# Graph network on one core: one-hots from a constant PSUM bank, distances and weighed products in PSUM

**Profile.** One profiled execution on the slowest core, in us unless ns is written; L12 is line 12 of the kernel. 1 busy time (PEld: TensorE's weight loads), 2 busy tenths in 40 slices (PEclk: granted clock), 3 DMA queues, 4 the chain that ended last, 5 costly groups with the idle time before them and its releaser, 6 DMA issues. The chain is left out here.

```text
span 14505.6 us, 217117 instructions
## 1 busy us (share of the span) xinstructions
PE 6101.2 (42%) x41742; PEld 4794.2 (33%) x41743; DVE 4404.3 (30%) x18474; ACT 3763.8 (26%) x13496; POOL 9272.0 (64%) x8348
## 2 busy tenths in 40 slices
PE   4444444444555555552333333233333333333333
PEld 2222122123444444442333333233333333333333
DVE  4444444445444444443111111211111111111111
ACT  2444444443222222221111111111111111111111
POOL 5555555555888888884666666566666666666665
DMA  4333333334455555542111111111111111111111
GB/s 115 101 102 100 97 96 95 94 96 66 62 61 61 61 61 62 61 61 47 16 16 16 16 16 16 20 16 16 16 16 16 16 22 16 16 16 16 16 16 21
DMA packets 805018, 671.16 MB, mean 46 GB/s; under 512 B 417876, under 2 KB 663828, under 8 KB 802727
## 3 DMA queue, kind: packets, MB, share of 16 engines
q0 software_dynamic: 452736, 234.14, 14.8%
q1 hardware_dynamic: 349659, 430.53, 11.3%
q10 hardware_dynamic: 2588, 6.12, 0.1%
HBM read 562.94 MB, written 107.13 MB: 46 GB/s over the span
## 5 line engine op out<-in xcount | busy, mean ns | idle before, releaser
L725 POOL DMA_INDIRECT table<-table,idx x4992 | 4900.3, 982 | 3003.1 <-issue 1544.4
L801 PE MATMUL psum_acc<-table 128*128 128x48 f32 (+1 forms) x12288 | 2854.8, 416 | 5083.8 <-DVE acc L765 2683.5
L801 PEld LDWEIGHTS psum_acc<-table 128*128 128x128 f32 x12288 | 2697.3, 329 | 5241.3 <-issue 5241.3
L1071 POOL DMA_INDIRECT sums<-rows,idx x1664 | 2620.6, 1575 | 577.2 <-issue 435.1
L504 POOL DMA_INDIRECT rows<-table,idx x1668 | 1689.8, 1013 | 1593.6 <-ACT idx L554 1109.8
L775 DVE TENSOR_TENSOR table<-iota,dstf 128x512 f32 x1536 | 1063.9, 693 | 2852.3 <-remote 1462.0
L732 ACT CAST idx<-srow 128x4 int32 (+1 forms) x1266 | 243.2, 193 | 6337.6 <-DVEq L783 4122.5
L765 DVE TENSOR_TENSOR acc<-acc,psum_acc x1539 | 311.8, 203 | 3547.7 <-remote 2403.7
L693 PE MATMUL psum_acc<-parts,onehot 128*128 128x48 bf16 x6144 | 338.4, 215 | 1633.2 <-DVE onehot L637 1504.7
L992 PE MATMUL psum_exp<-table,onet 128*128 x6144 | 431.8, 219 | 1384.6 <-DVE onet L915 1141.0
L743 ACT ACTIVATE table<-table,w 128x48 f32<-128x48 f32 x3328 | 840.9, 323 | 12.0 <-DMA table<-table,idx 12.0
(11 more groups left out here) (183 smaller groups left out, 7772.8 us busy)
## 6 DMA issues: line engine op xcount, KB each, us to landing
drow<-rows_dram SPq DMA_DIRECT2D x832, 128.0 KB
lrow<-in_logit_rows SPq DMA_DIRECT2D x416, 256.0 KB
table<-table,idx POOLq DMA_INDIRECT x4992
srcrow<-rows_dram SPq DMA_DIRECT2D x416, 128.0 KB
hid_dram<-hid SPq DMA_DIRECT2D x416, 96.0 KB
hid<-hid_dram SPq DMA_DIRECT2D x416, 96.0 KB
rows<-table,idx POOLq DMA_INDIRECT x1668
sums<-rows,idx POOLq DMA_INDIRECT x1664
```

What stands on the lines that cost most here:

```text
L725: pool.indirect_dma_start(out=ring[:, u, 0:cols], out_offset=None, in_=src_table, in_offset=bass.IndirectOffsetOnAxis(ap=idx[:, u:u + 1], ...
L801: last = nc.tensor.matmul(psum_acc[:, ds(win & 1, 1), 0:cols].rearrange("p r c -> p (r c)"), hot[:, j % 2, u, :], ring[:, j * G + u, 0:col ...
L1071: pool.indirect_dma_start(out=sums[c], out_offset=bass.IndirectOffsetOnAxis(ap=idx[:, slot:slot + 1], axis=0), in_=rows[:, slot, 0:CS], in ...
```

**Timings so far.**

| | before |
|---|---|
| measured time, median of 3 | 12131.9 us (12123.6 to 12135.7) |
| span of the profiled execution | 14505.6 us |
| busy, TensorE matmul | 6101.2 us (42%) |
| busy, VectorE | 4404.3 us (30%) |
| busy, ScalarE | 3763.8 us (26%) |
| busy, GpSimd | 9272.0 us (64%) |

**Reference program.**

```python
h = jnp.maximum(_layernorm(x), 0.0)
msgs = h[src] * edge_weight[:, None]                       # layer 0
x = x + jax.ops.segment_sum(msgs, dst, num_segments=N)
...
gate = silu(edge_attr @ W1.T + b1) @ W2.T + b2             # layer 1
adapt_logit = sum(emb[z[src]] * (emb[z[dst]] @ adaptW.T))
...
seg_max = jax.ops.segment_max(e[:, 0], dst, num_segments=N)   # layer 2
```

**Change tried.** A constant is kept in a PSUM bank: `step[p, n] = n - p`. The first pass's one-hot, once `iota == dst` from two SBUF inputs, becomes `(step + node) == dst`, where `node[p, k] = 128 k + p`, in a three-operand instruction that reads `step` from PSUM. The distances `pen` and the weighed products `prod` of the first pass are written to the two PSUM banks `psum_comb`, which only layer 1 used; `prod` has one buffer there instead of two. To free a bank for the constant, `psum_acc` has one bank, and the light passes accumulate in the two banks of the MLP instead.

```diff
-        pen = scratch[:, 0:GW]
...
-        psum_acc = ctx.enter_context(nc.psum_tensor("psum_acc", [P, 2, 512], f32))
+        psum_acc = ctx.enter_context(nc.psum_tensor("psum_acc", [P, 1, 512], f32))
+        psum_step = ps("psum_step", [P, 512])
+        step = psum_step[:, 0:P]
...
-        psum_mlp = [ps(f"psum_mlp{r}", [P, 512]) for r in range(2)]
+        psum_pair = ctx.enter_context(nc.psum_tensor("psum_pair", [P, 2, 512], f32))
+        psum_mlp = [psum_pair[:, r, :] for r in range(2)]
...
+                link(nv.tensor_scalar(step, iota[:, 0:P], node[:, 0:1], None, ALU.subtract))
...
+            pen = psum_comb[0][:, :]
+            prod = psum_comb[1][:, 0:G * C].rearrange("p (u c) -> p u c", u=G)
...
-                        nc.scalar.copy(parts[:, par, :, 0, 0:cols], prod[:, par, :, 0:cols]).then_inc(s_part0, 1)
+                        nc.scalar.copy(parts[:, par, :, 0, 0:cols], prod[:, :, 0:cols]).then_inc(s_part0, 1)
...
-                            last = nc.scalar.activation(prod[:, j % 2, u, 0:cols], rows[:, j % RING * G + u, 0:cols], ACT.Copy,
+                            last = nc.scalar.activation(prod[:, u, 0:cols], rows[:, j % RING * G + u, 0:cols], ACT.Copy,
...
-                        nv.tensor_tensor(rest[:, :, 0:cols], prod[:, par, :, 0:cols], parts[:, par, :, 0, 0:cols], ALU.subtract).then_inc(s_rest, 1)
+                        nv.tensor_tensor(rest[:, :, 0:cols], prod[:, :, 0:cols], parts[:, par, :, 0, 0:cols], ALU.subtract).then_inc(s_rest, 1)
...
-                                nv.tensor_tensor(onehot[:, :, :], iota[:, ds(k * P, P)].unsqueeze(1).to_broadcast([P, G, P]),
-                                                 dstf[:, ds(i * U + j * G, G)].unsqueeze(2).to_broadcast([P, G, P]),
-                                                 ALU.is_equal).then_inc(s_hot, 1)
+                                nv.scalar_tensor_tensor(out=onehot[:, :, :], in0=step.unsqueeze(1).to_broadcast([P, G, P]),
+                                                        scalar=node[:, ds(k, 1)],
+                                                        in1=dstf[:, ds(i * U + j * G, G)].unsqueeze(2).to_broadcast([P, G, P]),
+                                                        op0=ALU.add, op1=ALU.is_equal).then_inc(s_hot, 1)
```

More of the change, by code:

```diff
@@ L751, in _ @@
                     nv.memset(acc_flat, 0.0).then_inc(s_clear, 1)
-                    nv.memset(psum_acc[:, :, 0:CS], 0.0).then_inc(s_clear, 1)
+                    nv.memset(psum_pair[:, :, 0:CS], 0.0).then_inc(s_clear, 1)
                     dve.wait_ge(s_clear, 2)
@@ L765, in keep @@
                         nv.tensor_tensor(block_acc, block_acc,
-                                         psum_acc[:, ds((win + 1) & 1, 1), 0:cols].rearrange("p r c -> p (r c)"), ALU.add).then_inc(s_made, 1)
+                                         psum_pair[:, ds((win + 1) & 1, 1), 0:cols].rearrange("p r c -> p (r c)"), ALU.add).then_inc(s_made, 1)
                     with dve.Fori(0, TURNS) as i:
@@ L800, in _ @@
                                 for u in range(G):
-                                    last = nc.tensor.matmul(psum_acc[:, ds(win & 1, 1), 0:cols].rearrange("p r c -> p (r c)"),
+                                    last = nc.tensor.matmul(psum_pair[:, ds(win & 1, 1), 0:cols].rearrange("p r c -> p (r c)"),
                                                             hot[:, j % 2, u, :], ring[:, j * G + u, 0:cols],
```

**Effect.** New time over old: 0.9912, so faster.

The changed kernel took 12,024.2 us (12,018.6 to 12,026.4) against 12,132.4 us: a ratio of 0.9912 (95% interval 0.9898 to 0.9926), 108 us faster. The prediction had the side right, and the time lies in its range, but the gain is three times the 35 us that it gave.

The account below looks back on a forecast made before the run. The prediction held that no engine is full in the first pass, so savings count only where an engine came last. About 35 us of at most 105 us of gather time would reach the end: 12,097 us, between 11,990 and 12,165.

Parts of the forecast that it names:

- the side right: Whole kernel: faster by over 0.2% at chance 0.45, within 0.2% at 0.40, slower at 0.15.
- the 35 us that it gave: End of the kernel: about a third of GpSimd's at most 105 us of freed gather time arrives, 35 us.
- Operations with two SBUF inputs might hold up gathers: First pass: a gather beside the masked maximum took 1.35 us, mostly 0.95; one PSUM input might free GpSimd time.
- GpSimd's saving is at most 105 us: First-pass gathers: taking one VectorE input from PSUM frees at most 0.063 x 1,668 = 105 us.
- A gather beside the one-hot took 0.95 us all the same, so even that is uncertain: First pass: one profile row showed an unslowed gather of 0.95 us beside the one-hot, putting the saving in doubt.
- A third of it reaches the end, because GpSimd waited a third of the time for indices: First pass: GpSimd idle for indices a third of the time, gathers up to three groups ahead, so 35 us arrives.
- VectorE waited 818.5 us of 2,500 for TensorE's products before its accumulating add: First pass: VectorE's 818.5 us wait was cited as a sign that no engine is full there.
- The new one-hot stays near 0.69 us: First-pass VectorE: a PSUM input brings no visible surcharge or discount, so the one-hot stays near 0.69 us.
- This could cost 50 us at the end, at some 0.1 us a window: Strongest opposing case: three-operand form with PSUM costs VectorE 0.1 us on 512 windows, 50 us, giving 12,180 us.
- One product buffer brings no new wait: First-pass products: ScalarE's overwrite already waits for the subtraction that reads them, so a single PSUM buffer adds no wait.
- The rival: First pass, from the experiments: ScalarE's shorter PSUM writes made the gain; products back in SBUF would cost 30 to 58 us.

**Why the forecast had the side right and the size wrong.**

The cause of the 108 us: GpSimd sets the pace of the first pass with its 1,668 gathers, and a VectorE operation with both inputs in SBUF holds up a gather that begins shortly behind its start. The change gives the one-hot, the masked maximum and the first subtraction one input from PSUM. The gather's mean fell from 1,024 ns (old operations, new bank layout, a profiled execution of 12,133.5 us) to 950, which is 1,707.6 - 1,584.2 = 123.4 us of GpSimd's time. In the first pass 119.9 us of it came through, and 108 at the end of the kernel.

The sum by pass, GpSimd's busy time plus idle time before its gathers or scatters, from those two profiles:

| pass | old operations | changed | difference |
|---|---|---|---|
| first pass | 1707.6 + 544.4 | 1584.2 + 547.9 | -119.9 |
| layer 1 | 2623.9 + 576.9 | 2622.6 + 592.9 | +14.7 |
| light passes | 4869.0 + 1700.1 | 4867.2 + 1698.6 | -3.3 |

That is -108.5 us, and the two spans differ by 12,133.5 - 12,024.6 = 108.9. Layer 1's pass, which the change does not touch but for bank names, lost 15 us. This goes with the transfers of the DMA queue that the profile calls "instruction" (q14). The changed kernel and the three runs with an operand or a buffer put back in SBUF moved 274 packets in it, most of them during layer 1's pass, and GpSimd was idle for 591 to 593 us ahead of its scatters there. The kernel before, the run with the bank layout alone and the two with one more VectorE operation moved 24 or 25 packets and were idle for 577. Whether these transfers are the cause is not shown, as no run changed them alone.

Point by point:

- *Operations with two SBUF inputs might hold up gathers.* Right, and shown. With only the one-hot's constant moved from PSUM to SBUF the kernel took 12,076.9 us instead of 12,024.2, and the gathers 56.4 us more, while the one-hot itself took 753 ns instead of 750. With only the distances back in SBUF the ratio to the kernel before was 0.9971 instead of 0.9912 and the gathers took 69.2 us more; with only the products back, 9.2 us more. These sum to 134.8, somewhat above the 123.4 of all three together. A part of the 9.2 belongs to that execution, as the untouched gathers of the light passes grew too (977 ns against 975). An operation that nobody needs cost 34.4 us more with two SBUF inputs than with one.
- The Trainium skill states this contention in "SBUF — State Buffer", section "Who interferes with whom": a VectorE instruction with two SBUF inputs gets the second through a read interface that GpSimd shares, and contends with a GpSimd instruction that reads SBUF. The trace agrees: gathers, which take their indices from SBUF, took 1.29 us on average beside the old masked maximum and 0.94 beside the new. The same section reports that a `tensor_tensor` had not stalled a DMA issued by GpSimd; here such an operation raised the gather's mean from 951 to 974 ns, so for a gather with its indices in SBUF the measurement decides otherwise.
- *GpSimd's saving is at most 105 us.* Somewhat low: 123.4 us at the measured pace. The 1,013 ns came from a profiled execution that took 14,505.6 us; there GpSimd often stood idle, and fewer of its gathers met VectorE's work: 330 of 1,668 took over 1.0 us, against 530 with the old operations at the measured pace.
- *A gather beside the one-hot took 0.95 us all the same, so even that is uncertain.* The row was misread. That gather had begun before the one-hot, as the timeline of the kernel before shows:

```profile
1504.09 0.95 POOL L504 DMA_INDIRECT rows<-table,idx  x1 [0.30 <-issue]
1504.19 0.69 DVE L637 TENSOR_TENSOR onehot<-iota,dstf 128x512 bf16 x1 [0.43 <-issue]
```

Gathers that begin behind the one-hot's start are held: with the old operations, 58 of them that began at least 0.05 us behind it and 0.2 us before its end took 1.21 us on average.

- *A third of it reaches the end, because GpSimd waited a third of the time for indices.* This is the step that failed. The 828.0 us of waits in 2,500 were waits of that long execution, not of the kernel as measured. In a profiled execution of 12,133.5 us with the old operations GpSimd waited 72.5 us for indices in the whole first pass, so nearly all of the gathers' saving reached the end of the pass. In the changed kernel its gathers follow each other every 0.95 + 0.30 = 1.25 us: 4 x 1.25 = 5.0 us a group, 2,085 us in 417 groups, of the 2,132.1 that the pass takes. Nor did the third follow from the waits themselves: an engine that waits for indices a third of the time does not wait for them in the other two thirds. The warning stood on the page: a profiled span 2,374 us longer than the measured time. The stages had not grown alike: busy plus idle of GpSimd's gathers in the first pass is 3,283.4 us there against 2,252.0, and of its scatters in layer 1's pass 3,197.8 against 3,200.8. In the first pass it had changed which engine came last.
- *VectorE waited 818.5 us of 2,500 for TensorE's products before its accumulating add.* This too belongs to that execution, and its row names no engine ("remote"). At the measured pace the add had 42.2 us of idle time ahead of it in the whole first pass, not 1,134.1.
- *The new one-hot stays near 0.69 us.* It takes 0.75 us; 512 windows make that 28 us more for VectorE. *This could cost 50 us at the end, at some 0.1 us a window.* No row gave the 0.1, and it cost almost nothing: 350 us more of VectorE's work in the same windows, with an input from PSUM, lengthened the first pass by 6 us; the kernel took 12,018.2 us, as layer 1's pass was about 15 us shorter there. The 0.06 us belong to the three-operand form and not to PSUM: with the constant in SBUF the one-hot took 753 ns.
- *One product buffer brings no new wait.* The profiles fit: ScalarE waits for gathered data (273.6 us), not for the subtraction.
- The rival, that ScalarE's shorter writes to PSUM (690 against 721 ns, 288 against 323) made the gain, falls with the run that moved only the one-hot's constant: ScalarE's writes stayed short, and half the gain was gone. It falls with the products back in SBUF too: ScalarE took 323 ns a column again and the kernel lost about 10 us, where the rival asked for 30 to 58.

**What to carry to other kernels.**

Where GpSimd issues gathers back to back and sets the pace, look at which VectorE operations take both tensor inputs from SBUF: moving one input to PSUM can pay even if VectorE's own instruction gets longer. Before waits are weighed, hold the profiled execution's span against the measured time; if they differ by many per cent, the list of waits may name the wrong engine. Busy durations were safer here: the gather's mean differed by 11 ns between the two executions, its wait for indices by a factor of 15. A cheap test of an engine's room is one more operation that nobody reads, once with each placement of its operands.

**What the runs showed of the hardware.**

- Whether a gather is held up depends on when it begins. With the old operations, from 600 to 1,400 us, 19 gathers that began within 0.05 us of a one-hot's start, on either side, kept their 0.94 or 0.95 us. Those that began later were held until a fixed time after the operation's end: 79 that began inside a masked maximum (at least 0.05 us behind its start and 0.2 us before its end) all ended 0.80 to 0.83 us behind its end, and 58 that began so inside a one-hot 0.81 to 0.83 us behind that. A single gather's row therefore says little, and the mean over 1,668 says more.
- The masked maximum is not held in turn: in the same stretch the old one took 685 ns when it began beside a gather and 680 when it did not. The second one-hot is. It reads one tensor (uint16, 128 x 512) in 0.34 us, holds up gathers, and is held by them: from 600 to 1,400 us of the changed kernel 35 of 196 began 0.48 to 0.69 us behind a gather's start, and all ended 1.05 to 1.07 us behind that start, so they took up to 0.58 us. So two SBUF inputs are not the only case. No run here tried to remove what this operation and the second subtraction still cost.
- The three-operand form takes 750 ns where the two-operand form takes 690 to 695 for the same 512 elements, and the place of the input (PSUM or SBUF, 750 or 753) does not change it.
- ScalarE writes 48 elements to PSUM in 288 ns and to SBUF in 323, and 512 in 690 and 721.
